# All expert chunks of three batches behind the attention, chain pieces two slots apart, and identity turns on TensorE ahead of the first weights

## The chip, the cores and the metric

The kernel runs on one core of a Trainium2 chip. The metric is the device time of one execution in microseconds; lower is better. Engines are named as in the profile: PE is TensorE (PEld its weight loads), DVE is VectorE, ACT is ScalarE, POOL is GpSimd, SP is SyncE, which here only issues DMAs.

## The reference

One decoder layer on x of shape (4, 256, 256): 4 batches of 256 tokens of width 256, all in fp32. Three blocks follow each other, each with a residual and a layer norm:

```python
x = layernorm(x + attention(x))        # 16 heads of 128; weights = fp4 codes * block scales (blocks of 32 rows)
x = layernorm(x + xattn(x, guw, dw))   # per batch: smooth-quant int8 gate/up product, silu(gate)*up, int8 down product
x = layernorm(x + ffn(x))              # 8 experts, top 2 per token

# ffn, for all tokens xt:
logits = clip(xt @ gate_w.T, -50, 50); top_w, top_idx = top_k(logits, 2); rw = softmax(top_w)
deltas = softmax(expert_atom_weights) @ atoms; weighted = deltas * sigmoid(importance)
vals = einsum('tk,tks->ts', rw, weighted[top_idx])
out = xt @ W.T + segment_sum((xt[:, cols] * vals).T, rows).T
```

## The kernel before

Every fp32 product is made as three fp32r products (high by high, high by low, low by high; `three`, L620), so for each operand one engine makes the rounded high part and another the low part.

**The attention** runs in 64 steps, one for a head of a batch. In step n PE turns the probabilities of head n (`turn_probs`), makes q and k of step n+3 (12 products), half of v for a pair of heads (6), the output product of step n-1 (6), the scores of step n+2 (6) and the weighted sum of step n (6). ACT makes the high parts and the exponentials, DVE the low parts, maxima and inverse sums, POOL scales the probabilities (`normalise`). The weights come in 56 groups c of 128x512 codes with their scales: SP loads one into one of three staging tiles (`load_group`, one DMA for the codes and four that spread the scales over 32 partitions each), DVE multiplies (`make`), ACT rounds (`high`), POOL subtracts (`lower`). `prep_step(c)` is the step at which group c is made.

**The order** is written out by hand: every engine walks through the same slots s, six to a step (`PER`), and behind the attention through further slots up to `END` with no attention work in them. A table gives each piece of the other work its slot. `CHAIN_AT[g]` is the slot at which the chain of batch g begins: first norm, smooth-quant products, second norm, gate product and routing, some 30 pieces, each on one engine and each waiting for the one before. Three chains run in the slots of the attention, the fourth (g = 3) behind it. The names `X1T` to `SHARES` are the distances of the pieces from the chain's start.

**The expert chunks**: the last block multiplies each batch with a wall of 8 expert matrices (built out of a table in DRAM, which `scatter` fills, SP reads back at `RAW_AT`, and ACT and POOL copy from `WALL_AT` on) in 8 chunks f of 128 tokens by 512 columns, six products each (`chunk`). ACT multiplies each result by the routing weights (`scale_chunk`), POOL adds them up (`add_chunk`). The chunks of batches 0 and 1 lie in attention slots and all use the PSUM bank `link`, so each waits until ACT has read the one before. Those of batch 2 lie behind the attention, in four banks, those of batch 3 at the very end, in eight.

## Time and profile before

| | us |
|---|---|
| median of 3 runs | 533.23 (529.86 to 534.01) |
| the profiled execution, its own time | 528.22 |
| its span | 526.5 |
| PE busy | 430.8 (82%) |
| DVE busy | 329.3 (63%) |
| ACT busy | 302.4 (57%) |
| POOL busy | 266.1 (51%) |
| mean granted clock of PE | 0.942 of full |

Durations below come from the profiled execution. In a timeline a row gives the start, the time from first start to last end, the instruction, and in brackets how long the engine had been idle and who released it. Matmuls overlap, so the distance between two starts is what one costs in a stream, not its duration. "PEclk" is the granted clock: 1.00 is 2.4 GHz, 0.50 is 1.2 GHz. Before the first record of the clock, at 24.7 us, the profile shows 1.00 although the distances between products are those of 1.2 GHz.

### The profile page before, as it was taken

Reading aid. Unit: us, or ns where it says so; the run is one execution under the profiler, and the core shown is the slowest. Engines: PE = TensorE matmul, PEld = TensorE weight load, DVE = VectorE, ACT = ScalarE, POOL = GpSimd, SP = SyncE. Lnnn points to the kernel's source line nnn. Section 1 sums busy time; section 2 is a strip of 40 time slices with the busy share of each in tenths; the row PEclk is TensorE's granted clock in tenths of the full one; section 3 lists DMA queues with packets and bytes.
Section 4 is the critical chain, followed back from the end, with each engine's and each line's share of the span. In section 5 each row is a group of like instructions: output and inputs, shape, how many; then the busy total and the mean of one; then the engine's idle time right before and its main releaser. Section 6 shows DMA issues by size and latency. Waiting matters only on the chain.

```text
span 526.5 us, 9125 instructions
## 1 busy us (share of the span) xinstructions
PE 430.8 (82%) x3121; PEld 402.9 (77%) x3121; DVE 329.3 (63%) x762; ACT 302.4 (57%) x784; POOL 266.1 (51%) x341
## 2 busy tenths in 40 slices
PE   1679998889899979979979889897987886356665
PEld 1569997789898979969979878787987775255454
DVE  1366759777677657758778674587676537443335
ACT  2265444666676689658676655675664655344321
POOL 3173314787877667645445414483551545314324
PEclk9999889999999989989999999998998999968768
DMA  7538993443546651025433300124241000000000
GB/s 177 120 74 211 160 214 101 82 96 90 114 96 136 180 164 20 2 70 79 111 87 88 81 1 1 40 72 102 79 81 42 0 2 20 2 1 0 1 20 20
DMA packets 42093, 39.96 MB, mean 76 GB/s; under 512 B 7344, under 2 KB 40568, under 8 KB 41592
## 3 DMA queue, kind: packets, MB, share of 16 engines
q1 hardware_dynamic: 38736, 37.12, 30.1%
q0 software_dynamic: 2624, 1.72, 2.0%
q10 hardware_dynamic: 688, 0.55, 0.4%
q8 instruction: 25, 0.41, 0.3%
q14 instruction: 20, 0.16, 0.1%
HBM read 36.15 MB, written 3.22 MB: 75 GB/s over the span
## 4 chain that ended last, share of the span: by engine, by line
PE 48%; DVE 14%; POOL 13%; ACT 11%; issue 8%; DMA 4%; SPq 1%; ACTq 0%; POOLq 0%; DVEq 0%
PE qk_ps L621 3%; PE ptp L680 3%; POOL w_lo L454 3%; PE qk_ps L623 3%; PE qk_ps L622 3%; POOL prob L467 3%; ACT prob L1027 3%; PE out_ps L621 2%; PE link L621 2%; PE score L621 2%; PE out_ps L622 2%; PE score L623 2%; PE score L622 2%; PE out_ps L623 2%; PE o_ps L621 2%
## 5 line engine op out<-in xcount | busy, mean ns | idle before, releaser
L467 POOL TENSOR_SCALAR prob<-prob,rinv 128x256 f32<-128x256 f32 x128 | 78.9, 638 | 131.5 <-DVE rinv L1267 131.2
L454 POOL TENSOR_TENSOR w_lo<-code,w_hi 128x512 fp32r<-128x512 f32 x55 | 77.9, 1416 | 53.4 <-ACT w_hi L1006 53.1
L621 PE MATMUL qk_ps<-xt_hi,w_hi 128*128 128x256 f32 x256 | 80.7, 315 | 20.3 <-DVE qk_lo L1273 8.8
L1273 DVE SCALAR_TENSOR_TENSOR qk_lo<-qk_ps,bias,qk_hi 128x256 fp32r<-128x256 f32 x128 | 55.9, 478 | 50.5 <-ACT qk_hi L1037 50.2
L623 PE MATMUL qk_ps<-xt_hi,w_lo 128*128 128x256 f32 x256 | 74.5, 291 | 0.0
L622 PE MATMUL qk_ps<-xt_lo,w_hi 128*128 128x256 f32 x256 | 74.4, 291 | 0.0
L1045 ACT ACTIVATE o_hi<-o_ps,bias 128x256 fp32r<-128x256 f32 x64 | 30.6, 479 | 72.2 <-PE o_ps L623 72.2
L1037 ACT ACTIVATE qk_hi<-qk_ps,bias 128x256 fp32r<-128x256 f32 x128 | 54.1, 479 | 26.5 <-PE qk_ps L623 26.3
L621 PEld LDWEIGHTS qk_ps<-xt_hi,w_hi 128*128 128x128 f32 x256 | 50.7, 198 | 23.5 <-DVE qk_lo L1273 10.1
L1027 ACT ACTIVATE prob<-score,negmax 128x256 f32<-128x256 f32 x128 | 60.1, 481 | 6.3 <-DVE negmax L1285 6.3
L1285 DVE TENSOR_REDUCE negmax<-score 128x2 f32<-128x512 f32 x64 | 43.8, 685 | 22.0 <-PE score L623 21.7
L622 PEld LDWEIGHTS qk_ps<-xt_lo,w_hi 128*128 128x128 f32 x256 | 51.1, 199 | 0.0
L623 PEld LDWEIGHTS qk_ps<-xt_hi,w_lo 128*128 128x128 f32 x256 | 51.0, 199 | 0.0
L1280 DVE SCALAR_TENSOR_TENSOR o_lo<-o_ps,bias,o_hi 128x256 fp32r<-128x256 f32 x64 | 30.8, 481 | 32.0 <-ACT o_hi L1045 31.5
L537 POOL TENSOR_TENSOR acc<-acc,part 128x512 f32<-128x512 f32 x20 | 26.0, 1299 | 45.9 <-ACT part L1194 45.9
L1263 DVE TENSOR_TENSOR pt_lo<-ptp,pt_hi 128x512 fp32r<-128x512 f32 x64 | 44.1, 689 | 4.0 <-ACT pt_hi L1020 1.7
L621 PE MATMUL out_ps<-w_hi,o_hi 128*128 128x256 f32 x128 | 40.6, 317 | 3.3 <-DVE o_lo L1280 3.3
L680 PE MATMUL ptp<-ident,prob 128*128 128x128 f32 x256 | 39.3, 277 | 1.8 <-POOL prob L467 1.7
L1006 ACT CAST w_hi<-code 128x512 fp32r<-128x512 f32 x56 | 35.1, 630 | 9.6 <-DVE code L1248 6.9
L1020 ACT CAST pt_hi<-ptp 128x512 fp32r<-128x512 f32 x64 | 37.7, 589 | 2.2 <-PE ptp L680 2.2
L621 PE MATMUL v_ps<-w_hi,xt_hi 128*128 128x256 f32 x128 | 38.1, 298 | 1.1 <-DVE v_lo L1289 1.1
L621 PE MATMUL score<-qk_hi 128*128 128x256 f32 x128 | 37.6, 294 | 0.0
(290 smaller groups left out, 1322.5 us busy)
## 6 DMA issues: line engine op xcount, KB each, us to landing
code<-in_L_attn_wq_codes SPq DMA_DIRECT2D x14, 256.0 KB, 2.5
scal<-in_L_attn_wq_scales SPq DMA_DIRECT2D x56, 64.0 KB, 3.6
code<-in_L_attn_wv_codes SPq DMA_DIRECT2D x14, 256.0 KB, 2.5
scal<-in_L_attn_wv_scales SPq DMA_DIRECT2D x56, 64.0 KB, 3.3
code<-in_L_attn_wo_codes SPq DMA_DIRECT2D x14, 256.0 KB, 2.7
scal<-in_L_attn_wo_scales SPq DMA_DIRECT2D x56, 64.0 KB, 2.4
code<-in_L_attn_wk_codes SPq DMA_DIRECT2D x13, 256.0 KB, 2.6
scal<-in_L_attn_wk_scales SPq DMA_DIRECT2D x52, 64.0 KB, 3.8
```

What stands on the lines that cost most here:

```text
L454: pool.tensor_tensor(weights(c, w_lo_sb), code[c % STAGES][:, :], weights(c, w_hi_sb).bitcast(F32), ALU.subtract).then_inc(w_lo["pool"], 1)
L467: pool.tensor_scalar(prob[n % 2][:, q, :], prob[n % 2][:, q, :], rinv[n % 2][:, q:q + 1], 1.0, ALU.mult, ALU.mult).then_inc(prob_made, 1)
L621: pe.matmul(dst, lh, rh, start=start, stop=False)
L622: pe.matmul(dst, lh, rl, start=False, stop=False)
L623: return pe.matmul(dst, ll, rh, start=False, stop=stop)
L680: last = pe.transpose(ptp[:, k, q * P:(q + 1) * P], prob[n % 2][:, q, k * P:(k + 1) * P], ident[:, :])
L1020: act.copy(flat(pt_hi), flat(ptp)).then_inc(pt_high, 1)
L1027: last = act.activation(prob[n % 2][:, q, :], score[:, q, :], ACT.Exp, bias=negmax[n % 2][:, q:q + 1], accum_out=rowsum[n % 2][:, q:q + 1])
L1037: act.activation(qk_hi[n % 2][:, m, :], qk_ps[:, m, :], ACT.Identity, bias=bias[:, at:at + 1]).then_inc(qk_high, 1)
L1263: dve.tensor_tensor(flat(pt_lo), flat(ptp), flat(pt_hi).bitcast(F32), ALU.subtract).then_inc(pt_low, 1)
L1273: dve.scalar_tensor_tensor(qk_lo[n % 2][:, m, :], qk_ps[:, m, :], bias[:, at:at + 1], qk_hi[n % 2][:, m, :].bitcast(F32), ALU.add, ALU.sub ...
L1285: dve.tensor_reduce(negmax[n % 2][:, :], score[:, :, :], AX.X, ALU.max, negate=True).then_inc(max_made, 1)
```

## The change

- **Chunks.** The 24 chunks of batches 0, 1 and 2 all lie behind the attention now (`FFN_AT` counts from `CHAIN_AT[3]`), the first from three slots ahead of the last chain on. They use the four banks link, score, ptp and o_ps in turn. The transposed second-norm rows of each batch get tiles of their own, in space that the attention leaves free. ACT scales two chunks of four, POOL adds these two together, and DVE adds the other two straight into the result (`mix_chunk`), as it did before for batch 3 alone. PE makes chunk c of a half batch once the reader of the same bank is done with the half before.
- **Distances.** Pieces of a chain lie two slots apart instead of one, two or three; chains 1 and 2 begin at slots 263 and 336 instead of 260 and 330.
- **Weights.** Groups 8 to 31 are made a step sooner, and POOL lowers groups from 8 on ahead of the probabilities of the step behind it. SP asks for each of these groups a step sooner too.
- **Start.** The scales of the first three groups come as four rows each, and PE spreads them to 128 partitions by an fp32 product with a block mask. DVE reads them from PSUM. PE makes 28 turns of the identity into v_ps: 8 ahead of x, 10 ahead of the three spreads, 10 ahead of the first q and k. The bias rows are asked for ahead of group 1, and x of batch 1 is turned in step -1 instead of ahead of everything.
- **Setup of the table.** 16 small products at a time (8 columns each) are cut into four pieces of four, between other products; the wall is copied one step later (`WALL_AT` 157 instead of 151).

The core of the diff:

```diff
-    return FIRST - 1 if c < 3 else max(c - 5, -1) if c < 32 else c if c < 44 else c + 4
+    return FIRST - 1 if c < 3 else max(c - 5, -1) if c < 8 else c - 6 if c < 32 else c if c < 44 else c + 4
+def low_step(c):
+    return prep_step(c) + (c >= 8)
...
-CHAIN_AT = [190, 260, 330, 393]
+CHAIN_AT = [190, 263, 336, 393]
...
-MM1, DEQ1, TANH, ACTIVE, AMAX2, SMOOTH2, UNSMOOTH2, SDW, SA = 32, 34, 35, 37, 38, 39, 41, 41, 42
+MM1, DEQ1, TANH, ACTIVE, AMAX2, SMOOTH2, UNSMOOTH2, SDW, SA = 38, 40, 42, 44, 46, 48, 50, 50, 52
...
-X2T, X2HI, X2LO, GATE, READ, ROUTE, PLACES, ROUTE_EXP, SHARES = 71, 73, 74, 77, 79, 80, 81, 81, 83
+X2T, X2HI, X2LO, GATE, READ, ROUTE, PLACES, ROUTE_EXP, SHARES = 79, 81, 82, 84, 86, 88, 89, 90, 91
...
-FFN_AT = [[CHAIN_AT[g] + 84 + 3 * f for f in range(FS)] for g in range(2)] + [
-    [CHAIN_AT[3] + t for t in (24, 27, 33, 34, 35, 46, 47, 60)], [CHAIN_AT[3] + GATE + 1] * FS]
+FFN_AT = [[CHAIN_AT[3] + t for t in ts] for ts in (
+    (-3, -2, -1, 1, 2, 3, 6, 10), (15, 16, 17, 21, 23, 28, 31, 35), (39, 41, 43, 45, 55, 57, 63, 70),
+    (GATE + 1,) * FS)]
...
-WALL_AT = 151
+WALL_AT = 157
...
+            if c < STAGES:
+                eng.dma_start(block_rows[:, k, :].rearrange("b (k f) -> b k f", k=2), rows).then_inc(blocks_in, 16)
             eng.dma_start(code[k][:, :].rearrange("p (k f) -> p k f", k=2), src).then_inc(w_in[k], 16)
-            for b in range(4):
+            for b in range(4) if c >= STAGES else []:
...
+            def add_chunks(g, j):
+                pool.wait_ge(f_scaled, HALF * (TB * g + j + 1))
+                then(pool.tensor_tensor(acc[j][:, :], acc[j][:, :], part[j][:, :], ALU.add))
+                pool.tensor_tensor(acc[j][:, 0:D], acc[j][:, 0:D], acc[j][:, D:2 * D], ALU.add).then_inc(sum_made, 1)
...
+            def keep_busy(times):
+                for _ in range(times):
+                    pe.transpose(flat(v_ps)[:, 0:P], ident[:, :], ident[:, :])
             pe.wait_ge(consts, 2)
+            keep_busy(8)
             turn_x(0, flat(score))
+            keep_busy(10)
+            pe.wait_ge(blocks_made, 3)
+            pe.wait_ge(blocks_in, 16 * STAGES)
+            for c in range(STAGES):
+                pe.matmul(first_banks[c], blocks, block_rows[:, c, :], start=True, stop=True).then_inc(spread_first, 1)
             pe.wait_ge(b_in, 48)
             pe.transpose(o_bank[:, 0:3 * HEADS], brow, ident[0:3 * HEADS, 0:3 * HEADS]).then_inc(bias_turned, 1)
-            turn_x(1, flat(ptp))
             pe.wait_ge(consts, CONSTS)
-            pe.wait_ge(bias_ready, 1)
+            keep_busy(10)
             for n in range(FIRST, STEPS + 1):
+                if n == -1:
+                    turn_x(1, flat(ptp))
...
+            def mix_chunk(g, f):
+                j, c = f // CHUNKS, f % CHUNKS
+                dve.wait_ge(f_made, FS * g + f + 1)
+                for e in range(2):
+                    ins = dve.scalar_tensor_tensor(x2[g][:, j, 0:D], f_bank(g, f)[:, e * D:(e + 1) * D],
+                                                   weight[g][:, j, 2 * c + e:2 * c + e + 1], x2[g][:, j, 0:D],
+                                                   ALU.mult, ALU.add)
+                    if e == 0:
+                        then(ins)
+                ins.then_inc(f_mixed, 1)
```

PE at the program's start. `v_ps<-ident` is a turn of the identity, `block_rows` holds the scales of the first groups. Before:

```order
L630 MATMUL score<-ident,xb0 128x128 x4
L959 MATMUL o_ps<-ident,brow_56 128x48
L630 MATMUL ptp<-ident,xb1 128x128 x4
L621 MATMUL qk_ps<-xt_hi0,w_hi0 128x256
L622 MATMUL qk_ps<-xt_lo0,w_hi0 128x256
```

and now:

```order
L981 MATMUL v_ps<-ident 128x128 x8
L644 MATMUL score<-ident,xb0 128x128 x4
L981 MATMUL v_ps<-ident 128x128 x10
L990 MATMUL link<-block_rows_55,blocks_56 128x512
L990 MATMUL out_ps0<-block_rows_55,blocks_56 128x512
L990 MATMUL out_ps1<-block_rows_55,blocks_56 128x512
L992 MATMUL o_ps<-ident,brow_58 128x48
L981 MATMUL v_ps<-ident 128x128 x10
L635 MATMUL qk_ps<-xt_hi0,w_hi0 128x256
```

The turn of x of batch 1 (`ptp<-ident,xb1`) is gone from here, and turns and spreads stand ahead of the first q product.

ACT in the attention, in chain 1 (pieces of the chain are `s_t` and `q_t`; chunks of batch 0 are `acc<-link` and `part<-link`). Before:

```order
L1045 ACTIVATE o_hi<-o_ps,bias 128x256
L1020 CAST pt_hi<-ptp 128x512
L1194 ACTIVATE part0<-link,weight 128x256 x2
L1027 ACTIVATE prob0,rowsum0<-score,negmax0 128x256 x2
L1086 ACTIVATE q_t_75<-out_ps1,round_bias 128x512
L1037 ACTIVATE qk_hi0<-qk_ps,bias 128x256 x2
L1194 ACTIVATE part1<-link,weight 128x256 x2
L1051 CAST v_hi0<-v_ps 128x512
L1086 ACTIVATE q_t_75<-out_ps1,round_bias 128x512
L1045 ACTIVATE o_hi<-o_ps,bias 128x256
L1020 CAST pt_hi<-ptp 128x512
```

and now, in the same part of the attention:

```order
L1079 ACTIVATE o_hi<-o_ps,bias 128x256
L1054 CAST pt_hi<-ptp 128x512
L1061 ACTIVATE prob0,rowsum0<-score,negmax0 128x256 x2
L1071 ACTIVATE qk_hi0<-qk_ps,bias 128x256 x2
L1085 CAST v_hi0<-v_ps 128x512
L1114 ACTIVATE s_t_76<-out_ps1,round_bias,q_inv 128x256 x2
L1079 ACTIVATE o_hi<-o_ps,bias 128x256
L1054 CAST pt_hi<-ptp 128x512
L1061 ACTIVATE prob1,rowsum1<-score,negmax1 128x256 x2
L1071 ACTIVATE qk_hi1<-qk_ps,bias 128x256 x2
L1120 ACTIVATE q_t_77<-out_ps1,round_bias 128x512
```

The readings of `link` are gone from between the attention's instructions.

ACT from the first norm of batch 3 on (`x1_1<-out_ps0`), behind the attention. Before:

```order
L1099 ACTIVATE x1_1<-out_ps0,shift0,rstd0 128x256 x2
L1099 ACTIVATE x2_0_77<-h_76,shift1,rstd1 128x256 x2
L1067 ACTIVATE s_t_74<-v_ps,unsmooth 128x256 x2
L1166 CAST x2t_hi_79<-out_ps1 128x512
L1080 ACTIVATE s_t_74<-qk_ps,round_bias,q_inv 128x256 x2
L1170 COPY x2_0_77<-out_ps1 128x264
L1170 COPY x2_0_77<-link 128x264
L1174 ACTIVATE gap<-gap 128x2
L1080 ACTIVATE s_t_74<-v_ps,round_bias,q_inv 128x256 x2
L1086 ACTIVATE q_t_75<-qk_ps,round_bias 128x512
```

and now:

```order
L1133 ACTIVATE x1_1<-out_ps0,shift0,rstd0 128x256 x2
L1221 ACTIVATE acc0<-link,weight0 128x256 x2
L1221 ACTIVATE part0<-score,weight0 128x256 x2
L1114 ACTIVATE s_t_76<-out_ps1,round_bias,q_inv 128x128 x4
L1221 ACTIVATE acc1<-link,weight0 128x256 x2
L1221 ACTIVATE part1<-score,weight0 128x256 x2
L1120 ACTIVATE q_t_77<-out_ps1,round_bias 128x512
L1101 ACTIVATE s_t_76<-v_ps,unsmooth 128x256 x2
L1125 COPY row<-out_ps1 128x256
L1221 ACTIVATE acc0<-link,weight1 128x256 x2
L1114 ACTIVATE s_t_76<-qk_ps,round_bias,q_inv 128x256 x2
L1221 ACTIVATE part0<-score,weight1 128x256 x2
```

Pieces of chain 2 (the `s_t`, `q_t` and `row` that read out_ps1) are now behind that norm instead of ahead of it, and scalings of chunks of batches 0 and 1 stand between the pieces of both chains.

## Rows read from the trace of the kernel before

**Rows 1.** Windows: stretch, length, busy us per engine, PEclk, DMA share, GB/s.
```profile
29.83:81.26 51.43, 48.53 (x361) 46.27 (x361) 33.69 (x69) 24.91 (x69) 23.17 (x26) 0.90 0.88 177
293.18:346.83 53.65, 46.85 (x333) 42.49 (x332) 30.77 (x79) 32.01 (x85) 21.43 (x31) 1.00 0.09 23
384.74:435.29 50.55, 42.16 (x286) 38.38 (x285) 28.57 (x70) 27.47 (x74) 21.22 (x26) 0.97 0.14 27
453.84:526.50 72.66, 41.71 (x172) 32.78 (x170) 29.73 (x99) 23.76 (x55) 25.73 (x40) 0.76 0.02 8
```

**Rows 2.** Timeline, PE: start, us busy; first instruction of four head steps.
```profile
106.42 0.60 PE L680 MATMUL ptp<-ident,prob 128*128 128x128 f32 x4
111.16 0.60 PE L680 MATMUL ptp<-ident,prob 128*128 128x128 f32 x4
...
328.37 0.60 PE L680 MATMUL ptp<-ident,prob 128*128 128x128 f32 x4
...
338.36 0.60 PE L680 MATMUL ptp<-ident,prob 128*128 128x128 f32 x4
```

**Rows 3.** Timeline, PE: two starts, one expert chunk of six products apart.
```profile
510.65 0.39 PE L621 MATMUL ptp<-wall_hi,x2t_hi 128*128 128x512 f32 x1
...
512.04 0.39 PE L621 MATMUL o_ps<-wall_hi,x2t_hi 128*128 128x512 f32 x1
```

**Rows 4.** Waits of PE, 36 to 395 us: total, times, longest us.
```profile
PE qk_ps L621 <- POOL w_lo L454: 8.7, 5, 2.6
PE qk_ps L621 <- DVE qk_lo L1273: 6.7, 4, 3.0
PE out_ps L778 <- ACT x L1099: 3.5, 1, 3.5
PE link L621 <- ACT part L1194: 2.6, 5, 0.8
```

**Rows 5.** Timeline, ACT, step 26: the wait for the table read.
```profile
185.18 1.11 ACT L1058 CAST wall_hi<-raw 128x512 fp32r<-128x512 f32 x1 [3.40 <-DMA raw<-table]
```

**Rows 6.** Timeline, DVE, then PE, at the start.
```profile
9.56 0.69 DVE L1246 SCALAR_TENSOR_TENSOR code<-code,scal 128x512 f32<-128x512 f32 x1 [2.26 <-DMA scal<-in_L_attn_wq_scales]
...
15.46 0.69 DVE L1253 TENSOR_TENSOR w_lo<-code,w_hi 128x512 fp32r<-128x512 f32 x1
...
16.40 0.55 PE L621 MATMUL qk_ps<-xt_hi,w_hi 128*128 128x256 f32 x1 [2.81 <-DVE w_lo L1253]
...
18.04 0.42 PE L622 MATMUL qk_ps<-xt_lo,w_hi 128*128 128x256 f32 x1
18.25 0.42 PE L623 MATMUL qk_ps<-xt_hi,w_lo 128*128 128x256 f32 x1
...
24.99 0.28 PE L621 MATMUL score<-qk_hi 128*128 128x256 f32 x1
```

**Rows 7.** Line 705: count and duration ns min/median/max of an fp32 product.
```profile
L705 PE MATMUL out_ps<-xb,ident x8: 591/623/1062, 40.8 to 343.8; 128*128 128x512 f32 x8
```

**Rows 8.** DMA issues, KB each, median us to landing; then timeline of DVE.
```profile
scal<-in_L_attn_wk_scales SPq DMA_DIRECT2D x52, 64.0 KB, 3.8
...
table<-zeros SPq DMA_DIRECT2D x1, 2052.0 KB, 25.2
...
brow<-in_L_attn_bq ACTq DMA_DIRECT2D x1, 8.0 KB, 6.2
...
73.12 0.69 DVE L1248 TENSOR_TENSOR code<-code,scal 128x512 f32<-128x512 f32 x1 [4.11 <-DMA scal<-in_L_attn_wv_scales]
```

**Rows 9.** Windows, as Rows 1: a stretch behind the attention.
```profile
458.20:468.40 10.20, 6.10 (x26) 4.89 (x24) 4.31 (x16) 4.20 (x9) 3.24 (x8) 0.50 0.00 1
```

**Rows 10.** Timeline behind the attention: PE, ACT and DVE.
```profile
503.82 1.12 PE L842 MATMUL qk_ps<-ident,x 128*128 128x128 f32 x4 [6.87 <-ACT x L1099]
...
512.65 0.84 ACT L1194 ACTIVATE acc<-score,weight 128x256 f32<-128x256 f32 x2 [1.69 <-DVE weight L1408]
...
513.70 1.00 DVE L1418 SCALAR_TENSOR_TENSOR x<-o_ps,weight,x 128x256 f32<-128x256 f32 x2 [1.09 <-PE o_ps L623]
```

More of the change, by code:

```diff
@@ L178, in program @@
         gap, share = sb("gap", [P, TB]), sb("share", [P, TB, 2])
-        weight, second = sb("weight", [P, TB, EXPERTS]), sb("second", [P, TB, EXPERTS])
+        weight = [sb(f"weight{g}", [P, TB, EXPERTS]) for g in range(B)]
+        second = sb("second", [P, TB, EXPERTS])
         slab_words = 2 * KT * (WIDE + D + EXPERTS) + 4096 + 2 * TB * EXPERTS
@@ L592, in _ @@
             for n in range(FIRST, STEPS + 1):
+                for c in range(8, NG):
+                    if low_step(c) == n and lowered_by(c) == "pool":
+                        lower(c)
                 tail(PER * n)
@@ L600, in _ @@
                 tail(PER * n + 1)
-                for c in groups_at(n):
-                    if made_by(c) == "pool":
-                        make(c)
                 tail(PER * n + 2)
@@ L854, in route @@
                     for k in range(KT):
-                        last = three(gate_bank(g, j)[:, 0:D + EXPERTS], x2t_hi[:, k, rows], x2t_lo[:, k, rows],
+                        last = three(gate_bank(g, j)[:, 0:D + EXPERTS], x2t_hi[g][:, k, rows], x2t_lo[g][:, k, rows],
                                      wall_hi[:, k, WIDE:], wall_lo[:, k, WIDE:], k == 0, k == KT - 1)
@@ L876, in chunk @@
                 for k in range(KT):
-                    last = three(f_bank(g, f), x2t_hi[:, k, rows], x2t_lo[:, k, rows], wall_hi[:, k, cols],
+                    last = three(f_bank(g, f), x2t_hi[g][:, k, rows], x2t_lo[g][:, k, rows], wall_hi[:, k, cols],
                                  wall_lo[:, k, cols], k == 0, k == KT - 1)
@@ L1205, in _ @@
             act.wait_ge(bias_ready, 1)
[L1206 to L1208 removed]
+            high(2)
+            for n in range(FIRST, STEPS + 1):
+                if n == -1:
                     high_x(1, flat(ptp))
[L1210 removed]
                 if 0 <= n < STEPS:
@@ L1530, in tail @@
                         shares(g)
+                    for f in range(FS):
+                        if g < B - 1 and f % CHUNKS >= HALF and s == MIX_AT[g][f]:
+                            mix_chunk(g, f)
+                            if f % CHUNKS == CHUNKS - 1:
+                                take_sum(g, f // CHUNKS)
                     t = s - STATS3_AT[g]
```

253 lines of the change are left out of this document (121 added, 132 removed).

## The prediction

> **What bounds the kernel now.** First the windows by stage [rows 1]. In the attention (29.83 to 453.84 us) PE is busy over 85% of nearly every stretch, so what is taken off PE there comes back as time; behind it, for 72.66 us, PE is busy for 41.71 and has a granted clock of 0.76, so waits set the pace. Then the pace of a step [rows 2]: a plain step takes 111.16 - 106.42 = 4.74 us (40 products about 0.12 us apart), a step with two expert chunks 338.36 - 328.37 = 9.99. A chunk costs 512.04 - 510.65 = 1.39 us of PE at full clock [rows 3]; two of them and two chain pieces (0.9) make 4.74 into 8.4, the other 1.6 us are waits for the bank. Then PE's waits in the attention [rows 4]: half a dozen kinds, each short, and 17 us of them without the chunks' own. The start is a chain of its own: first q product at 16.40, held up by DVE's low part of group 1 at 15.46, and full clock only from 24.99 on [rows 6].
>
> **Chunks out of the attention.** 16 chunks of batches 0 and 1 leave it: 16 x 1.39 = 22.2 us. Their waits go with them. The stretch 293.18 to 346.83 is six steps: 53.65 - 6 x 4.74 - 8 x 1.39 - the gate product (12 products, 1.4) - some 4 us of chain pieces = 8.7 us of waits; the stretch 384.74 to 435.29 is five steps: 50.55 - 23.7 - 11.1 - 1.4 - 3 = 11.4 [rows 1]. Of these 20 us I take 17, since the gate product stays and waits for its chain. Sum: -39.
>
> **Weights a step sooner.** PE waits 8.7 us in 5 pieces for POOL's low part of a group [rows 4]. Four of them are for groups 9, 13, 17, 21, needed at the start of the step behind the one in which POOL lowers them last. POOL now does it at that step's beginning, about four slots (3 us) sooner, more than the longest wait of 2.6. I take -7; the fifth is a group below 8 and stays. What is moved past what: the lowering now stands ahead of POOL's scaling of probabilities, which waits for DVE at that point anyway.
>
> **Table read.** ACT waits 3.40 us for the table in step 26 [rows 5], q and k stand behind it in its queue, and PE's longest wait for qk_lo is 3.0 [rows 4], after which the clock was half for a while. The copy is now six slots (4.7 us) later: -4.7 with the clock.
>
> **Distances.** PE waits 3.5 us once for the second first norm (x, L1099) [rows 4]; the turn is three slots later now, behind 30 more products (3.5 us): -5 with the half clock that followed. The other chain waits (7 to 9 us in PE's list, of which qk_lo is 3.7) and the half clock behind three of them are about 15 us of step time; two slots of 0.8 us per piece cover most pieces, which last 0.4 to 1.5 us. I take -11; bounds 0 and -15.
>
> **Small products in quarters.** The first stretch has a clock of 0.90 over 51.43 us [rows 1], that is 10.3 us at half clock; two thirds of it fall on the two steps with 32 small products each, which cost 1.7 us each. Between full-size products they should keep the clock: -3.4. Against that stands the DMA queue: the zeros of the table take 25.2 us to land, and group 10, asked for behind them, came so late that DVE waited 4.11 us [rows 8]. Now group 10 is asked for ahead of the zeros, but group 11 behind them, and it is needed a step sooner than before: DVE waits there about 10 us, PE about 6 of them. PE reaches that place some 8 us sooner than before, measured from the zeros, so 2.6 us are left of it: -2.6 in all.
>
> **Start.** The turns cost nothing while PE waits. One pass of a 128-column turn at half clock takes 0.21 us (as the 256-column products at 18.04 and 18.25 [rows 6]), so 18 turns and x end at 7.6 us. The three spreads are fp32 products of 512 columns in two passes; one pass lasted 591 to 1062 ns over both clocks [rows 7], so a spread is between 0.85 and 1.7. Block rows: the nearest price is 6.2 us for 8 KB of bias rows that stood behind other loads [rows 8], which with the issue gives 8.4; from below, the time of PE itself, 7.6. I take 8.4. Two spreads (groups 0 and 1) end at 10.1, DVE multiplies (0.69 [rows 6]), ACT rounds and DVE lowers (0.6 to 0.7 each): first q product at about 12 instead of 16.40. With full clock from there on, the 28 products that took 16.40 to 24.99 at half clock, and a wait of 1.9 us between, end at 17.5: -7.4. x of batch 1 now turns in line, with ACT's and DVE's copy behind it: +1.5. Sum -6. The Trainium skill ("DMA: Bandwidth & Descriptors", Anatomy of one DMA) puts the fixed part of a DMA at about 2.0 us; by that, an estimate, the rows are there by 4.5, PE's 7.6 decides and the sum is 0.8 less.
>
> **New stalls.** With plain steps of 4.74 all engines are nearer their limit where a chain runs beside the making of groups: +5 (0 to +20).
>
> **Behind the attention.** Now 24 chunks stand ahead of batch 3's instead of 8: 16 x 1.39 = 22.2 us more on PE, 16 x 0.84 - 8 x 0.84 more on ACT and 12 mixes of 1.00 us on DVE [rows 10], against fewer adds on POOL. PE has 72.66 - 41.71 = 31 us idle there [rows 1], the longest piece 6.87 before the last turn of x [rows 10], and much of the busy time is at half clock (0.50 from 458.2 to 468.4 [rows 9]). I went through the four queues in their new order with these durations: chain 3 loses 2.9 us where its x1 turn stands behind three chunks, 2.6 behind scalings on ACT, 1 to 2 each at four more places, and gets back some 5 from a higher clock and from POOL's shorter queue. +7.4; bounds 0 (all in the idle time) and +22.2 (none).
>
> **Sum.** 526.5 - 39 - 7 - 4.7 - 5 - 11 - 2.6 - 6 + 5 + 7.4 = 463.6 of span, 465.3 with the 1.7 us around it (528.22 against 526.5). The median of the runs was 533.23, 1% above the profiled execution, so for the median I take two thirds of that difference on top: 468.
>
> **Rivals.**
> - *Tail in series* (0.12). In the new order chunks wait for readers, readers for chain pieces, and PE gets nothing from its idle time: +22.2 instead of +7.4, 483. For it: ACT and DVE now hold both kinds of work in one queue. Against: four banks, where one bank cost only 0.8 us at a time for `part` [rows 4].
> - *Turns don't raise the clock* (0.14). No row shows turns of the identity alone for long. Then the first 28 products run at half clock as in [rows 6], the spreads cost 1.7 each and the last ten turns end at 14.9: start -1.5 instead of -6, 472.5. The Trainium skill speaks for it ("Perfetto Trace Analysis", Transposes): "Transposes have special mux logic to skip arithmetic for transposes."
> - *Other engines hold the steps* (0.08). DVE is busy for 30.77 us and ACT for 32.01 in the six steps from 293.18, chain and chunks included: 5.1 and 5.3 a step [rows 1], more than PE's 4.74. If queues in order leave gaps between these, a step takes 5.7 to 6.5 from step 32 on instead of 5.2: some 28 steps x 0.7, 488.
> - *Slower than before* (0.03). One mechanism: making groups a step sooner leaves a load two steps instead of two and a half. If loads took 20 us as behind the zeros, with three staging tiles and some 3 us in which each is read, a group would come every 23 / 3, about 8 us, instead of 4.74, over 24 groups 79 us: 547. It decides only from 3 x 4.74 - 3, about 11 us per load on; the slowest of the four matrices has a median of 3.8 to landing [rows 8].
> - *No effect* (0.01): the order on PE, ACT and POOL did move.
>
> **Numbers.** The forecast has 0.62, its own range is 454 to 478. The predicted time is 468. Range 452 to 488: it takes in the turns and series rivals and most of the third; below it lie no new stalls and a tail that hides all chunks. What a measurement can tell is about 1%. Faster by more: 0.95; within 1%: 0.02; slower: 0.03.
>
> **What the new profile would show.** First q product near 12 us and products 0.12 us apart from it on; a DVE wait for group 11 of about 10 us near step 5, none for groups 13, 17, 21; steps of 4.7 to 5.7 from step 27 to 60; last output product at 375 to 390; 75 to 85 us behind it, with a clock over 0.85. I am wrong if steps in the last third of the attention still take over 6.5 us, or if the tail is longer than 90.

## The result, and the profile after

The changed kernel takes 477.49 us (median of 4 runs, 476.4 to 479.36) against 533.62 (529.86 to 535.82): a ratio of 0.896, 95% interval 0.890 to 0.902. It is faster by 10%. The forecast was 468, with a range of 452 to 488. Here and below medians and ranges are of all executions, while ratios leave out those that lie over 1.5% above the fastest of the same kernel.

The profiled execution took 478.40 us of its own time, with a span of 476.6. Its page has first the busy times, then the span in 40 slices, of which PE and its clock are shown:

```profile
span 476.6 us, 9119 instructions
PE 428.8 (90%) x3155; PEld 401.0 (84%) x3155; DVE 346.5 (73%) x792; ACT 292.7 (61%) x760; POOL 250.2 (52%) x326
...
PE   8789998899999999999999978999898888897585
...
PEclk8889887999999999999999999999999999997778
```

PE does the same work in 50 us less. The clock row shows where the rest lies: half-clock stretches in the first seven slices and in the last four, none between (before there were five between 188 and 407 us).

The windows answer to [rows 1]: stretch, length, busy time per engine, granted clock, DMA share, GB/s. They are steps 4 to 6, steps 44 to 50, steps 56 to 60 and the part behind the last output product.

```profile
51.24:82.16 30.92, 28.73 (x186) 27.89 (x185) 17.84 (x30) 10.55 (x28) 7.30 (x9) 0.78 0.95 169
273.46:318.59 45.13, 40.50 (x329) 38.71 (x328) 33.66 (x90) 29.32 (x80) 18.56 (x31) 1.00 0.17 38
348.23:381.42 33.19, 28.64 (x235) 27.48 (x233) 26.16 (x71) 22.32 (x59) 16.72 (x24) 1.00 0.13 33
395.03:476.60 81.57, 61.68 (x282) 48.55 (x280) 50.43 (x150) 29.21 (x71) 29.28 (x46) 0.88 0.04 14
```

From the first products of each step, before and after, the span divides as follows (all from the two profiled executions):

| part | before | after | difference | forecast |
|---|---|---|---|---|
| up to step 0 | 29.83 | 25.04 | -4.8 | -6 |
| steps 0 to 3 | 26.7 | 26.2 | -0.5 | 0 |
| steps 4 to 8 | 37.5 | 42.5 | +5.0 | -2.6 |
| steps 9 to 21 | 71.4 | 63.7 | -7.6 | -7 |
| steps 22 to 25 | 19.0 | 20.2 | +1.2 | 0 |
| step 26 | 9.5 | 4.8 | -4.8 | -4.7 |
| steps 27 to 31 | 25.0 | 25.3 | +0.2 | 0 |
| steps 32 to 62 | 226.9 | 182.2 | -44.7 | -50 (39 + 5 + 11 - 5) |
| step 63 to the last output product | 8.0 | 5.1 | -2.9 | 0 |
| behind it | 72.66 | 81.57 | +8.9 | +7.4 |

The sum is -49.9 instead of -62.9. Two rows make the difference: steps 4 to 8 (7.6 us) and steps 32 to 62 (5.3 us); the others cancel. These are parts of one execution each. The ten other kernels made from the change (below) have 37.9 to 40.2 us in steps 4 to 8, 182.2 to 185.2 in steps 32 to 62, and 19.0 or 19.1 in steps 22 to 25, so the +1.2 there is this execution's.

**The start**, PE's timeline (start, time, instruction, idle time before it and its releaser):

```profile
1.58 1.97 PE L981 MATMUL v_ps<-ident 128*128 128x128 f32 x8 [1.58 <-POOL ident L449]
...
6.42 1.12 PE L990 MATMUL link<-block_rows,blocks 4*128 4x512 f32 x2
7.38 1.88 PE L990 MATMUL out_ps<-block_rows,blocks 4*128 4x512 f32 x4
...
9.44 2.40 PE L981 MATMUL v_ps<-ident 128*128 128x128 f32 x10
11.49 0.56 PE L635 MATMUL qk_ps<-xt_hi,w_hi 128*128 128x256 f32 x1
...
15.60 0.38 PE L635 MATMUL qk_ps<-xt_hi,w_hi 128*128 128x256 f32 x1 [1.92 <-DVE qk_lo L1302]
...
16.67 0.41 PE L635 MATMUL qk_ps<-xt_hi,w_hi 128*128 128x256 f32 x1
16.89 0.41 PE L636 MATMUL qk_ps<-xt_lo,w_hi 128*128 128x256 f32 x1
...
19.23 0.40 PE L635 MATMUL score<-qk_hi 128*128 128x256 f32 x1
```

The first q product is at 11.49 instead of 16.40. From 12.7 us its successors are 0.12 us apart, but behind the 1.92 us wait they are 0.21 apart again (16.67, 16.89): the granted clock was 1.00 from 5.9 us, 0.50 from 9.3, 1.00 from 12.7, 0.50 from 16.1 and 1.00 again from 19.5. The first of these falls, at 9.3, came behind no wait: from 3.75 on PE went from turns to spreads to turns without a break. No run here tells what it came from.

**Steps 4 to 6**, DVE and then PE:

```profile
72.26 0.69 DVE L1277 TENSOR_TENSOR code<-code,scal 128x512 f32<-128x512 f32 x1 [6.22 <-DMA scal<-in_L_attn_wo_scales]
...
73.79 0.39 PE L635 MATMUL qk_ps<-xt_hi,w_hi 128*128 128x256 f32 x1 [2.19 <-DVE qk_lo L1302]
```

This is the wait for group 11 behind the zeros: 6.2 us where 10 were expected. PE's q and k stand behind it in DVE's queue, and half clock follows from 74.2 to 81.0. A first such stretch (57.1 to 63.9) begins among the first small products, where PE shows no wait.

### The profile page after: what moved, and what is told of

Its sections match the earlier page's. It is cut to its first block, busy times and chain, and to the rows that moved or that the text cites. A ratio compares the mean times of both kernels' runs of the same rounds, so it can differ in the third digit from the quotient of the medians.

```text
span 476.6 us, 9119 instructions
## 1 busy us (share of the span) xinstructions
PE 428.8 (90%) x3155; PEld 401.0 (84%) x3155; DVE 346.5 (73%) x792; ACT 292.7 (61%) x760; POOL 250.2 (52%) x326
## 4 chain that ended last, share of the span: by engine, by line
PE 51%; DVE 15%; POOL 9%; ACT 8%; DMA 8%; issue 6%; SPq 2%; POOLq 0%; ACTq 0%; DVEq 0%
PE ptp L694 4%; PE qk_ps L635 4%; DMA scal<-in_L_attn_wo_scales 4%; DMA table<-summed,place 4%; POOL prob L493 4%; PE qk_ps L637 4%; PE qk_ps L636 3%; POOL w_lo L480 2%; PE out_ps L635 2%; PE o_ps L635 2%; PE o_ps L637 2%; PE o_ps L636 2%; PE score L635 2%; PE out_ps L636 2%; PE out_ps L637 2%
## 5 line engine op out<-in xcount | busy, mean ns | idle before, releaser
L493 POOL TENSOR_SCALAR prob<-prob,rinv 128x256 f32<-128x256 f32 x128 | 83.9, 711 | 117.4 <-DVE rinv L1296 117.2
L480 POOL TENSOR_TENSOR w_lo<-code,w_hi 128x512 fp32r<-128x512 f32 x55 | 79.6, 1448 | 34.8 <-ACT w_hi L1040 34.5
L635 PE MATMUL qk_ps<-xt_hi,w_hi 128*128 128x256 f32 x256 | 79.6, 311 | 7.7 <-DVE qk_lo L1302 4.3
L636 PE MATMUL qk_ps<-xt_lo,w_hi 128*128 128x256 f32 x256 | 73.4, 287 | 0.0
L1314 DVE TENSOR_REDUCE negmax<-score 128x2 f32<-128x512 f32 x64 | 43.6, 682 | 10.4 <-PE score L637 10.2
L636 PEld LDWEIGHTS qk_ps<-xt_lo,w_hi 128*128 128x128 f32 x256 | 50.1, 196 | 0.0
L637 PEld LDWEIGHTS qk_ps<-xt_hi,w_lo 128*128 128x128 f32 x256 | 49.9, 195 | 0.0
L1309 DVE SCALAR_TENSOR_TENSOR o_lo<-o_ps,bias,o_hi 128x256 fp32r<-128x256 f32 x64 | 30.7, 480 | 19.8 <-ACT o_hi L1079 19.0
L1277 DVE TENSOR_TENSOR code<-code,scal 128x512 f32<-128x512 f32 x40 | 35.7, 893 | 7.1 <-DMA scal<-in_L_attn_wo_scales 6.2
L635 PE MATMUL out_ps<-w_hi,o_hi 128*128 128x256 f32 x128 | 39.3, 307 | 1.1 <-DVE o_lo L1309 1.1
L635 PE MATMUL score<-qk_hi 128*128 128x256 f32 x128 | 37.5, 293 | 0.0
```

The costliest lines, as they stand in the source:

```text
L480: pool.tensor_tensor(weights(c, w_lo_sb), code[c % STAGES][:, :], weights(c, w_hi_sb).bitcast(F32), ALU.subtract).then_inc(w_lo["pool"], 1)
L493: pool.tensor_scalar(prob[n % 2][:, q, :], prob[n % 2][:, q, :], rinv[n % 2][:, q:q + 1], 1.0, ALU.mult, ALU.mult).then_inc(prob_made, 1)
L635: pe.matmul(dst, lh, rh, start=start, stop=False)
L636: pe.matmul(dst, lh, rl, start=False, stop=False)
L637: return pe.matmul(dst, ll, rh, start=False, stop=stop)
L1314: dve.tensor_reduce(negmax[n % 2][:, :], score[:, :, :], AX.X, ALU.max, negate=True).then_inc(max_made, 1)
```

## Experiments

Each kernel's times are set beside the runs of the kernel before on the same chip. Those medians went from 527.6 to 533.6 between chips, so I compare runs of one chip where I can. Steps are read from the first product of each in its profile.

### The start: without the turns

```diff
-                for _ in range(times):
+                for _ in range(0 * times):
```

> The change without its 28 turns of the identity. Theory A (the turns bring the clock to its upper level sooner, as the changed kernel's full pace from 12.7 us on suggests): first q product still near 11.5 us, since the weights decide it, but the products up to the first scores at the half pace of 0.21 us, attention step 0 at 26 to 28.5 us instead of 25.04, the whole 1 to 3 us longer. Theory B (turns do nothing for the clock): step 0 within 0.5 us of 25.04 and the time unchanged.

Measured: 478.50 us (474.12 to 479.61), ratio 0.901 (0.895 to 0.908); no difference that the times can tell. Its spreads, in PE's timeline:

```profile
6.12 2.04 PE L990 MATMUL link<-block_rows,blocks 4*128 4x512 f32 x2 [1.20 <-DMA block_rows<-in_L_attn_wk_scales]
7.96 3.62 PE L990 MATMUL out_ps<-block_rows,blocks 4*128 4x512 f32 x4
```

Four passes of 512 columns take 3.62 us where the changed kernel's took 1.88: without the turns PE is at the lower level (1.2 GHz) there and stays at it until 20.8 us. Step 0 begins at 26.69, against 25.04 in the change and 24.8 to 25.9 in the six other kernels here whose start is the change's own. Theory A holds for the clock and is worth 1 to 2 us at step 0.

### The start: 8 turns more

```diff
             for n in range(FIRST, STEPS + 1):
+                if n == FIRST + 1:
+                    keep_busy(8)
                 if n == -1:
                     turn_x(1, flat(ptp))
```

> The change with 8 further turns of the identity between the first and the second set of q and k products, where PE waits 1.92 us for DVE's qk_lo (it restarts at 15.60) and then shows half clock from 16.1 to 19.5. Theory A (the clock falls because PE waits): the products from 16 us on stay at a distance of 0.12 us, step 0 begins 1 to 2 us sooner than the 25.0 to 25.9 of the five profiles with the same start, and the whole is about 1 us shorter, too little to be sure of by the times alone. Theory B (the clock falls whatever PE does there, or turns don't hold it): half clock again from about 16 on, step 0 unchanged or up to 1 us later.

Measured: 471.60 us (470.82 to 473.68), ratio 0.886 (0.880 to 0.892). PE's timeline:

```profile
15.85 0.39 PE L635 MATMUL qk_ps<-xt_hi,w_hi 128*128 128x256 f32 x1 [1.04 <-DVE qk_lo L1304]
...
16.55 0.28 PE L637 MATMUL qk_ps<-xt_hi,w_lo 128*128 128x256 f32 x1
16.67 0.28 PE L635 MATMUL qk_ps<-xt_hi,w_hi 128*128 128x256 f32 x1
```

At 16.67 the products are now 0.12 us apart, the clock is 1.00 from 13.1 to 54.0 us without a break, step 0 begins at 23.81, and the half clock that the change showed in step 1 (33.2 to 36.6) is absent too, as it is in three other profiles: steps 0 to 2 take 18.72 us instead of 20.28. Theory A: it was PE's wait that let the clock fall here. In the change and in the six other kernels with its start this wait is 1.92 us, and half clock begins 0.5 to 1.2 us behind it; in the two profiles with the eight turns and the clock up by then (this one and the one with all three edits, below) it does not. Against the kernel with turns behind the attention (below), on the same chip, it is 5.1 us shorter, and the two ranges don't touch. Between these two profiles 1.6 us lie before the last output product and 3.4 behind it, where the other kernel's own edit acts. Of the 1.6, 1.0 is there at step 0 already, and only that is shown to be this edit's.

### The small products undivided

```diff
-                for quarter in range(4):
+                for quarter in range(1):
...
-                        for t in range(4 * quarter, 4 * quarter + 4):
+                        for t in range(NS_TILES):
```

> The change with the small products of 8 columns undivided again, 16 in a row at the first quarter's slot, as before the change. Theory A (cutting them into quarters keeps the clock low for longer: 13.6 us at half clock in steps 4 to 6 against 6.8 before): steps 4 to 6 take 25 to 28 us instead of 30.9, the whole 3 to 6 us shorter. Theory B (the late scales of group 11 are what makes steps 4 to 6 long, DVE waiting 6.2 us there): steps 4 to 6 stay at 30 to 32. The forecast on record would have it 3 us longer.

Measured: 477.62 us (472.45 to 482.61), ratio 0.898 (0.889 to 0.907): no difference. Steps 4 to 6 take 27.8 us with 10.2 at half clock; DVE waited 7.94 us for group 11. But the kernels that keep the quarters and the one DMA of zeros are as far apart among themselves in these steps: 30.9 us in the change; 28.1, 26.6, 25.7, 25.5 and 25.5 in the profiles with the wall at 151, without 16 chunks, with 8 turns more, without turns, and with turns behind the attention; 13.6 us of half clock in the first and 6.8 in the others. What goes with the length is PE's own wait for qk_lo behind the late group: in the six profiles that show none, steps 4 to 6 take 25.5 to 25.7 us; in the five others, the change and this kernel among them, PE waits 0.8 to 2.5 us and they take 26.6 to 30.9. The change's 2.2 us of wait and its second half-clock stretch (3.4 us lost in 6.8) make 5.6 us, against the 5.4 between 30.9 and 25.5. So theory A falls as a price of 3 to 6 us, theory B names the right cause but not the length (27.8 us, not 30 to 32), and the times show no gain or loss by the quarters.

### The zeros in eight DMAs

```diff
-                if s == ZERO_AT:
+                if s in range(ZERO_AT - 6, ZERO_AT - 6 + 6 * EXPERTS, 6):
                     sp.wait_ge(zeros_made, 1)
+                    e = (s - ZERO_AT + 6) // 6
+                    sp.dma_start(parts[:, e, :], zeros[:, :]).then_inc(zeroed, 16)
```

> The change with the 2 MB of zeros for the table written by eight DMAs, one in each of the steps 1 to 8, instead of one. Theory A (group 11 is late because it stands behind the zeros): DVE's wait of 6.2 us at 72.26 goes, PE's 2.2 us wait for qk_lo and one stretch at half clock of 3.4 us or more with it: 3 to 6 us shorter. Theory B (the DMA engines are full there whatever the order, 88% busy from 30 to 81 us before): the wait moves to another group and the whole changes by under 1 us.

Measured: 475.11 us (475.03 to 476.96), ratio 0.899 (0.894 to 0.903). DVE's wait for group 11 is gone from the profile, as from both other kernels with eight DMAs (below), while in the eight kernels that keep the one DMA DVE waits 3.2 to 7.9 us for a group there. The cause of the late group was the transfer ahead of it (theory A). The price of 3 to 6 us is not shown: steps 4 to 6 take 25.5 us with one half-clock stretch, but so they do in the kernels without turns and with turns behind the attention, where the one DMA is kept and DVE waits 3.6 and 3.2 us without PE waiting behind it. Steps 9 to 21 take 2.2 us more than in the change, 1.9 of it in waits for POOL's probabilities. The median is 2.4 us below the change's, on another chip; the ratios, 0.899 and 0.896, show no gain.

### Groups 8 to 31 a step later again

```diff
-    return FIRST - 1 if c < 3 else max(c - 5, -1) if c < 8 else c - 6 if c < 32 else c if c < 44 else c + 4
+    return FIRST - 1 if c < 3 else max(c - 5, -1) if c < 32 else c if c < 44 else c + 4
...
-                    if c < 8 and lowered_by(c) == "pool":
+                    if lowered_by(c) == "pool":
```

> The change with groups 8 to 31 of the weights made and lowered when they were before. The forecast's term is 7 us for the waits at groups 9, 13, 17 and 21, against which the wait for group 11 should shrink: 5 to 8 us longer in steps 9 to 21 and 2 to 6 shorter in steps 4 to 8, the whole 0 to 5 longer. Rival (PE's waits for these groups only go over to POOL's probabilities or DVE): steps 9 to 21 stay within 2 us of 63.7.

Measured: 484.69 us (483.66 to 485.52), ratio 0.916 (0.911 to 0.921), 6 to 7 us above the kernel without turns and the one with undivided small products on the same chip, where 0 to 5 were expected. Steps 9 to 21 take 72.2 us instead of 63.7; steps 4 to 8, at 38.3, gain nothing over the 38.0 of most other profiles. PE's waits from 85 to 170 us (total, times, longest), first here and then in the changed kernel:

```profile
PE qk_ps L635 <- POOL w_lo L480: 6.2, 4, 2.6
```

```profile
PE ptp L694 <- POOL prob L493: 1.5, 3, 0.9
```

The four waits are back with their old length. The term of 7 us was right, and in the change only 1.5 us of waits for POOL's probabilities stand in their place (0.3 here).

### The wall at slot 151 again

```diff
-WALL_AT = 157
+WALL_AT = 151
```

> The change with the copy of the wall begun at slot 151 again instead of 157. The forecast's term: 4.7 us longer, from ACT's wait of about 3.4 us for the table read in step 26, PE's 3.0 for qk_lo and the half clock behind it. Rival (the table is read sooner now, since the groups ahead of it in SP's queue are asked for sooner): ACT waits under 1 us and nothing is lost.

Measured: 476.10 us (472.93 to 476.67), ratio 0.904 (0.899 to 0.909), against 0.896 (0.890 to 0.902) for the change. The median is 1.4 us below the change's, on another chip, and the ratio 0.8% above it, with intervals that overlap: the times can't tell a loss from none. The profile can, in step 26. The longest wait of ACT for the table, in its timeline:

```profile
175.87 1.15 ACT L1092 CAST wall_hi<-raw 128x512 fp32r<-128x512 f32 x1 [1.27 <-DMA raw<-table]
```

Step 26 takes 6.48 us, against 9.51 before and 4.75 in the change. SP's issue of the table read, in the kernel before and then in this one:

```profile
179.41 0.83 SPq L394 DMA_DIRECT2D raw<-table  x2
```

```profile
166.87 0.83 SPq L418 DMA_DIRECT2D raw<-table  x2
```

Step 24 begins at 174.89 and 164.47, so the read is asked for 4.5 us into the step before and 2.4 here. It stands in SP's queue behind the load of a group, which waits until POOL has lowered an older one; with groups lowered sooner SP is free sooner. With late groups and the wall at 157 the read is again asked for 4.5 us into that step (at 175.08, the step begins at 170.55), and step 26 takes 4.75 all the same. So the six slots suffice for the whole 4.8 us, and the weights a step sooner give at most 3.0 of them without the slots (step 26 takes 9.51, 8.90 and 7.36 us in the three kernels with the old groups and slot 151). The sum has the gain once, which is right.

### The kernel before without 16 chunks

```diff
+                if g < 2:
+                    pe.sem_inc(f_made, 1)
+                    return
```

and the same on ACT and POOL for what follows from these chunks.

> The kernel before without the 16 chunks of batches 0 and 1 (left out: their products, ACT's scalings and POOL's adds, so the last block of these two batches is not computed). It measures what they cost inside the attention. The forecast's term: 22.2 us of PE and 17 us of waits, 39 us shorter. Rival (other engines or the chains hold these steps, so PE's work comes back only in part): under 28 us shorter.

Measured: 501.25 us (496.24 to 501.96), ratio 0.951 (0.944 to 0.958), 26 us shorter. Steps 44 to 50 and 56 to 60 in its windows:

```profile
293.97:341.08 47.11, 41.79 (x330) 40.36 (x329) 34.67 (x94) 29.52 (x80) 16.58 (x31) 0.96 0.19 46
372.68:408.56 35.88, 30.70 (x239) 29.45 (x238) 27.62 (x70) 22.14 (x60) 13.50 (x19) 0.95 0.15 38
```

These steps took 59.99 and 50.55 us with the chunks; 27.6 of my 39 us are gained. PE's waits from 293 us to the last output product (total, times, longest) say why. Before, with the chunks:

```profile
PE link L621 <- ACT part L1194: 6.2, 8, 1.6
PE link L621 <- ACT acc L1194: 5.2, 3, 2.8
...
PE link L739 <- ACT part L1194: 2.4, 1, 2.4
```

and without them:

```profile
PE out_ps L783 <- ACT s_t L1088: 3.3, 2, 1.8
...
PE out_ps L710 <- ACT x L1107: 1.5, 1, 1.5
...
PE out_ps L796 <- ACT s_t L1088: 1.0, 1, 1.0
```

The chunks' own waits were 11.4 us, and 13.8 with a turn of the second block's gate/up rows that waits for the same bank (L739), not 17. When they go, PE waits for pieces of the chain for which it did not wait before: 5.8 us in the three kinds shown, none of which stands in the list with the chunks. All of PE's waits in this part add up to 26.8 us with the chunks and 19.8 without, so 7.0 us are saved by them; with the 22.2 us of work that is 29.2, and steps 32 to 62 save 28.9. The granted clock has a half-clock stretch in step 44 that was not there with the chunks.

### The kernel before with the new distances alone

```diff
-CHAIN_AT = [190, 260, 330, 393]
+CHAIN_AT = [190, 263, 336, 393]
...
-MM1, DEQ1, TANH, ACTIVE, AMAX2, SMOOTH2, UNSMOOTH2, SDW, SA = 32, 34, 35, 37, 38, 39, 41, 41, 42
+MM1, DEQ1, TANH, ACTIVE, AMAX2, SMOOTH2, UNSMOOTH2, SDW, SA = 38, 40, 42, 44, 46, 48, 50, 50, 52
...
-FFN_AT = [[CHAIN_AT[g] + 84 + 3 * f for f in range(FS)] for g in range(2)] + [
-    [CHAIN_AT[3] + t for t in (24, 27, 33, 34, 35, 46, 47, 60)], [CHAIN_AT[3] + GATE + 1] * FS]
+FFN_AT = [[CHAIN_AT[g] + 92 + 3 * f for f in range(FS)] for g in range(2)] + [
+    [CHAIN_AT[3] + t for t in (38, 40, 42, 43, 44, 52, 53, 65)], [CHAIN_AT[3] + GATE + 1] * FS]
```

> The kernel before with the new distances and starts of the chains alone; its chunks stay in the attention and in one bank, at the same distance behind their chain's routing weights, 8 slots later. The forecast's terms: 5 us for the first norm of batch 1's chain and 11 us for the other waits and the half clock behind them, 12 to 16 us shorter in the attention, and up to 3 us longer behind it, since chains 2 and 3 both end later. Rival (the pieces wait for other engines' queues, not for each other's length): 0 to 6 us shorter.

Measured: 513.14 us (509.39 to 517.21), ratio 0.973 (0.966 to 0.981), 14 us shorter. In steps 32 to 62 it gains 20.0 us, more than the 16 of the forecast (7.7 of them in steps 32 to 43, with two half-clock stretches). Behind the attention it loses 6.2, where up to 3 were expected. Windows, that part:

```profile
433.89:512.70 78.81, 47.18 (x186) 36.96 (x185) 35.31 (x108) 26.60 (x63) 26.52 (x40) 0.69 0.03 11
```

Chain 2 ends later and leaves more of its work behind the attention, at a clock of 0.69. In steps 32 to 62 the two parts alone save 28.9 and 20.0 us, together 44.7 in the change: 4.2 us count in both (up to 5.7 by the profiles of the change's other kernels, which have 182.2 to 183.7 us there with the groups early). What counts in both shows in PE's waits for the chunks' bank with the new distances alone, from 284 us to the last output product:

```profile
PE link L621 <- ACT part L1194: 3.4, 3, 1.5
...
PE link L739 <- ACT part L1194: 1.5, 1, 1.5
```

With 0.3 us for `acc` these are 5.2 us instead of 13.8: the distances take most of the chunks' waits away by themselves.

### The change without the same 16 chunks

```diff
+                if g < 2:
+                    pe.sem_inc(f_made, 1)
+                    return
```

and the same on ACT, POOL and DVE.

> The changed kernel without the same 16 chunks (left out: the same work, here products, scalings, adds and DVE's mixes). It measures what they cost behind the attention. The forecast's term: 7.4 us shorter. Rival 1 (in series with everything else): 22 us shorter. Rival 2 (they fill only waits, and keep the clock up): 0 to 3 us shorter, or longer, with more of the time behind the attention at half clock.

Measured: 468.83 us (468.37 to 469.22), ratio 0.891 (0.887 to 0.896); 7.3 us below the kernel with the wall at 151 on the same chip, 8.7 below the change on another. Windows, behind the attention:

```profile
390.19:466.60 76.41, 43.82 (x186) 34.67 (x184) 39.01 (x130) 23.32 (x55) 21.44 (x38) 0.76 0.04 14
```

76.4 us against 81.6: 22.2 us of PE's work at full clock cost 5.2 us there. PE's busy time falls by 17.9 only, as the clock falls from 0.88 to 0.76 with it: without the chunks the other products run slower. The forecast's 7.4 is near, in series (22.2) falls, and so does 0 to 3.

### Turns behind the attention

```diff
                     if t == X2T:
+                        if g == B - 1:
+                            keep_busy(30, flat(out_ps[1]))
                         turn_x2(g)
```

and 12 ahead of `turn_rows_second`, 5 ahead of `route`.

> The change with turns of the identity into a free bank at PE's three long waits behind the attention: 12 ahead of the second block's turns of batch 3 (3.17 us), 30 ahead of the turn of its second-norm rows (6.18 us), 5 ahead of its gate product (1.40 us). Theory A (the half clock of 17 us there, 436.0 to 442.8 and 449.6 to 459.8, comes from these waits): the granted clock of the stretch rises from 0.88 to above 0.95, two chunks of 2.7 us and the gate product and first chunks at full pace, 3 to 5 us shorter. Theory B (what PE gains there is waited away for ACT, DVE and POOL): clock up, time within 1 us. Theory C (turns outlast the wait): up to 2 us longer.

Measured: 476.69 us (475.17 to 477.69), ratio 0.895 (0.889 to 0.900). Windows, then two of PE's waits (total, times, longest):

```profile
390.15:475.00 84.85, 67.46 (x329) 54.59 (x327) 50.21 (x150) 29.43 (x71) 29.27 (x46) 0.91 0.04 13
```

```profile
PE qk_ps L857 <- ACT x L1139: 2.9, 1, 2.9
PE qk_ps L840 <- DVE s_t L1398: 2.9, 1, 2.9
```

The clock rose from 0.88 to 0.91 and the stretch is 84.9 us long instead of 81.6; with all three edits together (below) it is 82.2 at a clock of 0.94. PE's wait ahead of the second piece is 2.9 us instead of 0.27 (443.18 in the rows below). That is theory B, with a loss of up to 3 us that the runs can't tell from none: the other kernels made from the change that do the whole work without these turns have 81.1 to 85.8 us there. A higher clock of PE did not shorten this part. One thing that it waits for stands in DVE's timeline of the changed kernel, with PE's waits ahead of it:

```profile
436.75 1.09 PE L832 MATMUL qk_ps<-ident,s_t 128*128 128x128 f32 x4 [3.17 <-POOL s_t L553]
...
443.18 0.66 PE L840 MATMUL qk_ps<-ident,s_t 128*128 128x128 f32 x4 [0.27 <-DVE s_t L1392]
...
453.46 1.11 PE L857 MATMUL qk_ps<-ident,x 128*128 128x128 f32 x4 [6.18 <-ACT x L1133]
```

```profile
446.30 0.88 DVE L1399 SCALAR_TENSOR_TENSOR h<-qk_ps,q_scale,row 128x256 f32<-128x256 f32 x2
447.32 1.00 DVE L1443 SCALAR_TENSOR_TENSOR x<-o_ps,weight,x 128x256 f32<-128x256 f32 x2
448.36 0.43 DVE L1453 TENSOR_TENSOR x<-acc,x 128x256 f32<-128x256 f32 x1
448.82 0.69 DVE L1547 TENSOR_TENSOR h<-h,x 128x512 f32<-128x512 f32 x1
```

The last chain's h is ready at 447.2; a mix of batch 2's last chunk and the addition of its sum stand between it and the next piece, 1.5 us on the path to the end. This is a place of the kind that the +7.4 was made of. That moving these two behind the chain would give the 1.5 us back was not tried.

### Combinations

> The change with the zeros in eight DMAs, the 8 further turns at the start and the turns behind the attention together. If the gains add, 2.4 (measured for the zeros) + 1 + 3 to 5: 469 to 472 by the scale of the 477.5 measured for the change. If PE's clock is not what sets the time behind the attention: 474 to 475.

The zeros in eight DMAs, the 8 turns and the turns behind the attention: 475.63 us (471.27 to 480.63), ratio 0.896 (0.889 to 0.903). The profiled execution has a span of 469.5, the shortest of all that do the whole work, with step 0 at 23.25 and no half clock from 59.8 to 435.3, but the others took 475 to 481. Beside the kernel with turns behind the attention alone, on the same chip, it is 1.1 us shorter, with ranges that overlap.

> The change with the 8 further turns at the start (471.6 us alone) and the zeros in eight DMAs (475.1 alone, against 477.5 for the change), without turns behind the attention. If the gains add (the first is the start and the half clock of step 1, the second the wait for group 11): 468 to 470. If they overlap, since the first profile of the further turns shows steps 4 to 6 at 25.7 us already: 471 to 473. If turns at the start only shift where the clock falls later: 473 to 478 with executions as far apart as in the kernel with all three, 471 to 481.

The zeros and the 8 turns: 475.27 us (472.0 to 480.41, 6 runs), ratio 0.892 (0.887 to 0.896). The profiled execution took 480.41. PE's timeline:

```profile
8.62 3.62 PE L990 MATMUL out_ps<-block_rows,blocks 4*128 4x512 f32 x4
```

The program is the same up to there as in the kernel with 8 turns more, where these four took 1.87 us. Here they ran at the lower level although 18 turns and x stood ahead, the clock rose at 18.2, and step 0 began at 27.26. So the turns raised the clock early in nine profiled executions and not in the tenth, and at step 0 these two kernels are 3.5 us apart. Behind the last output product they are another 2.8 apart (84.3 and 81.4 us) with the same program there. What makes the spread of 8 us as a whole stays open, since only one execution of each kernel has a profile.

The kernel with 8 turns more, 471.60 us, has the shortest median of those that do the whole work. Its ratio, 0.886 (0.880 to 0.892), beats the change's 0.896 (0.890 to 0.902) by 1%, with intervals that overlap a little, and the two combinations that contain the same turns did not repeat it.

## Why the prediction was right and wrong, point by point

The time (477.49) lies in the stated range and at the upper end of the forecast's own (454 to 478). In part that is luck: the span shrinks by 49.9 us instead of 62.9, terms too high and too low lie in the same steps, and the allowance for the median (468 for 465.3; two thirds of the 5.01 us would make it 468.6) brings the forecast nearer. Three of the signs that it named failed: steps 27 to 60 were to take 4.7 to 5.7 us, the last output product was to come by 390 (it came at 395.0), and the products were to be 0.12 us apart throughout from the first q product. The sign of being wrong, steps over 6.5 us in the last third of the attention, is met in part: steps 43 to 63 average 6.1, but steps 56 to 60 average 6.64, and step 57 takes 9.4. The miss comes from the steps as follows.

- **Chunks out of the attention (-39).** The pace, 1.39 us of PE each, was right. The 17 us of waits failed: the waits for the chunks' bank were 13.8 us, the kernel without the chunks shows others in their place, and 7.0 us are saved. Measured alone 28.9 us in steps 32 to 62. I had got the 20 us by subtracting plain steps and pieces from a stretch, which gives also what the chain itself waits.
- **Distances (-5 and -11).** Measured alone 20.0 in steps 32 to 62, better than forecast; together with the chunks 4.2 less than the sum. The forecast of steps 32 to 62 missed by 5.3 us: the chunks gave 10.1 less than their term, the distances 4.0 more than theirs, and the 4.2 that count in both stand where the sum has +5 for new stalls.
- **Weights a step sooner (-7).** -7.6 in these steps; undone alone, +8.5 in these steps and +6 to +7 in the whole. Right in size and place, and no wait for groups 13, 17 and 21.
- **Table read (-4.7).** Step 26 gave 4.8, and the six slots alone suffice for it. The weights a step sooner give up to 3.0 of it by themselves, through SP's queue: I had passed SP's wait for `lower` over.
- **Small products and group 11 (-2.6).** The step that failed was "between full-size products they should keep the clock": a half-clock stretch begins among the first quarters in seven of the ten profiles that have quarters, and the other three have one at the second set. Undividing them changes nothing that the times can tell. DVE's wait for group 11 came as described, in step 6, at 6.2 us instead of 10, and PE's behind it at 2.2 instead of 6. With 25.5 + 12.5 us in steps 4 to 8, as in most of the profiles, the term would be +0.5; the change's profiled execution had +5.0, the rest being PE's wait and the half clock behind it, which the sum doesn't have.
- **Start (-6).** First q product at 11.49, forecast 12. The turns were not quite free: DVE's low part of group 1 ended at 10.97, and the last ten turns held PE until 11.49. The step "with full clock from there on" failed: the clock was at half until 12.7 and fell again behind the 1.92 us wait, and the first score product, which stands at 24.99 in [rows 6] and was put at 17.5, came at 19.23 (30 products stand ahead of it, not 28). That is -5.8 instead of -7.4; the turn of x cost 1.0 instead of 1.5. In the kernel with 8 turns in this wait the first score product is at 18.11 and step 0 at 23.81, where the forecast has 29.8 - 6 = 23.8; that this fits is in part the 0.6 us by which the turn of x was put too high. The rival "turns don't raise the clock" falls by the four spreads of 1.88 us against 3.62; the Trainium skill ("Perfetto Trace Analysis", Transposes) says of turns that they skip arithmetic. The rows here show that the granted clock rises with them all the same.
- **Block rows.** I took 8.4 us from the row of the bias rows and kept 7.6 beside it. The spreads began at 6.42, behind 18 turns that in part went at full clock. Without turns they wait for the last block rows until 6.12, which were issued at 2.25: 3.9 us, not 6.2. The bias rows, now ahead of the other loads of their queue, landed 2.4 to 2.7 us after their issue. The 2.0 us fixed part that the Trainium skill gives for a DMA on the gpsimd path ("DMA: Bandwidth & Descriptors", Anatomy of one DMA) is nearer to the bias rows; these rows come by SP and ACT, and for the block rows, put at 4.5 by it, it was too little by 1.6 us.
- **New stalls (+5).** Nothing in the record isolates this term. From step 32 to the last output product PE's waits add up to 16.2 us, all but 2 of them for pieces of a chain, the longest 2.7. Steps 27 to 60 average 5.85 us, above the forecast's 4.7 to 5.7. The sum itself, with 176.9 us for steps 32 to 62, has 5.7 a step there, so the 4.7 to 5.7 and the 5.2 of the third rival were lower than what it adds up to.
- **Behind the attention (+7.4).** +8.9, of which the chunks make 5.2. The rest goes with the later end of the chains, which alone costs the kernel before 6.2. The working counts eight more scalings on ACT; there are four (12 for the 24 chunks, 8 before). The clock is 0.88, forecast over 0.85; the length is 81.6, forecast 75 to 85.
- **Slower, and other engines hold the steps.** Group loads did not fall behind past step 6. DVE is busy for 33.66 of the 45.13 us of steps 44 to 50 and ACT for 29.32, so neither fills them as PE does with 40.50. But queues in order do leave gaps, which are the 16.2 us above, and 5.9 us a step in steps 32 to 62 lies within this rival's 5.7 to 6.5. Its price of 20 us is too high, as the steps missed by 5.3.

## What to carry to other kernels

Before work is taken off a path, list the waits that this work hides, and take them out of the gain: two changes that each fill the same wait don't add. Work put where an engine idles still has a price, here a quarter of its length (5.2 of 22.2 us). Raising PE's clock alone, in a stretch where it waits for other engines' queues, gave nothing here. An order change that frees a queue sooner moves every transfer behind it, so follow the queue before crediting a later slot.

## What was not expected of the hardware

- Turns alone raised the granted clock: it is 1.00 from 5.9 us, behind eight turns of the identity, four of x and part of the next ten, with the spreads at 0.47 us a pass instead of 0.9. That was so in nine profiles; in one execution of the same start they did not, and the clock rose at 18.2.
- Behind a single wait of 1.92 us of PE half clock followed, from 16.1 to 19.5 in the change and likewise in six other profiles; with eight turns in it, leaving 1.04, the clock held until 54.0. But it also fell at 9.3 with no wait ahead.
- One DMA of 2 MB delayed the load of a weight group behind it (256 KB of codes and its scales) until DVE had waited 6.2 us for the scales; written in eight pieces of 257 KB, one each step, the same bytes left no wait for that group.
